# A vision tower with 64 experts on one core: fill by rows, unread products, variance on ScalarE, one gate operation, end by tiles, negated means on VectorE

**Trace summary.** One profiled execution on the slowest core, in us unless ns is written; L12 is line 12 of the kernel. 1 busy time (PEld: TensorE's weight loads), 2 busy tenths in 40 slices (PEclk: granted clock), 3 DMA queues, 4 the chain that ended last, 5 costly groups with the idle time before them and its releaser, 6 DMA issues.

```text
span 234.5 us, 4462 instructions
## 1 busy us (share of the span) xinstructions
PE 163.5 (70%) x1402; PEld 113.3 (48%) x1402; DVE 135.6 (58%) x487; ACT 83.7 (36%) x229; POOL 107.2 (46%) x169
## 2 busy tenths in 40 slices
PE   0888899997999987888988305999998655530000
PEld 0334455664666655656575204888887433320000
DVE  1525646684768898886447781577777422229222
ACT  2010565555256676653552202555554101100000
POOL 4004322225836666675446750133330077777760
PEclk9999999999599999975555555999999999995555
DMA  6999799999998744300000118699742612224421
GB/s 245 390 315 291 231 379 422 425 414 361 389 289 227 225 141 130 117 22 25 22 22 15 35 45 246 170 257 286 249 121 81 192 41 55 56 52 121 118 73 34
DMA packets 29213, 42.96 MB, mean 183 GB/s; under 512 B 2752, under 2 KB 21376, under 8 KB 27904
## 3 DMA queue, kind: packets, MB, share of 16 engines
q1 hardware_dynamic: 26176, 35.27, 45.0%
q0 software_dynamic: 3008, 7.34, 10.6%
HBM read 24.45 MB, written 18.15 MB: 182 GB/s over the span
## 4 chain that ended last, share of the span: by engine, by line
PE 32%; DMA 21%; POOL 14%; issue 10%; DVE 8%; SPq 8%; ACT 3%; POOLq 1%; DVEq 0%; ACTq 0%
POOL X L1097 12%; DMA expert_rows<-EW 10%; DMA XE<-xe 6%; PE bank L583 5%; PE scores L484 5%; PE bank L575 4%; PE scores L473 3%; PE conv_counts L419 3%; DVE go L837 2%; SPq L307 2%; DMA expert_rows<-ys 2%; PE bank L459 2%; PE bank L507 2%; POOL expert_rows L1069 2%; PE scores L596 2%
## 5 line engine op out<-in xcount | busy, mean ns | idle before, releaser
L1097 POOL DMA_INDIRECT X<-expert_rows,slots x32 | 30.6, 956 | 21.8 <-DMA expert_rows<-ys 12.3
L1069 POOL DMA_INDIRECT expert_rows<-xrow,slots x32 | 32.4, 1013 | 14.6 <-issue 8.3
L419 PE MATMUL conv_counts<-X,W 128*128 128x512 f32 x48 | 26.9, 666 | 8.0 <-DVE W L776 6.6
L688 ACT ACTIVATE qm<-bank,bqm,C 128x128 f32<-128x128 f32 x64 | 24.1, 460 | 7.0 <-PE bank L452 7.0
L484 PEld LDWEIGHTS scores<-vg,ST 64*64 64x64 f32 x512 | 19.4, 156 | 10.2 <-issue 10.2
L973 DVE TENSOR_TENSOR hT<-bank,gs 64x256 f32<-64x256 f32 x34 | 14.5, 427 | 15.1 <-ACT gs L745 14.7
L1085 POOL DMA_DIRECT2D expert_rows<-ys x12 | 9.1, 762 | 27.5 <-DVE ys L987 27.5
L484 PE MATMUL scores<-vg,ST 64*64 64x16 f32 x512 | 20.9, 222 | 0.7 <-DVE ST L884 0.2
L1054 POOL TENSOR_TENSOR VE<-MV,EPS 128x3 f32<-128x3 f32 x20 | 4.0, 199 | 36.6 <-issue 15.2
L1055 POOL TENSOR_TENSOR RS<-VE,mhalf 128x3 f32<-128x3 f32 x20 | 17.8, 889 | 1.6
L837 DVE TENSOR_TENSOR go<-scores,vg 64x128 f32<-64x128 f32 x32 | 9.1, 286 | 15.3 <-PE scores L484 15.1
(11 more groups left out here) (129 smaller groups left out, 338.1 us busy)
## 6 DMA issues: line engine op xcount, KB each, us to landing
expert_rows<-EW SPq DMA_DIRECT2D x10, 1024.0 KB, 17.8
X<-xp SPq DMA_DIRECT2D x12, 512.0 KB, 10.8
xb<-expert_rows SPq DMA_DIRECT2D x16, 256.0 KB, 4.1
expert_rows<-ys POOLq DMA_DIRECT2D x12, 256.0 KB, 3.3
EW<-w SPq DMA_DIRECT2D x4, 512.0 KB, 4.3
EW<-wp SPq DMA_DIRECT2D x3, 640.0 KB, 6.4
XE<-xe SPq DMA_DIRECT2D x4, 384.0 KB, 13.0
expert_rows<-ys SPq DMA_DIRECT2D x4, 256.0 KB, 3.0
```

The lines of the kernel that those rows point to most:

```text
L419: mm = nc.tensor.matmul(CONV[:, :], w, x, start=(j == 0), stop=(j == NCH + 1))
L688: nc.scalar.activation(qm[:, t % 2, m], QK[:, 0:P], ACT.Identity, bias=bqm[:, m:m + 1], scale=head[:, m:m + 1])
L1069: pool.indirect_dma_start(buf, bass.IndirectOffsetOnAxis(ap=slots[:, k, t:t + 1], axis=0), xrow[:, t % XR], None).then_inc(sent[t % XR], 16)
L1097: pool.indirect_dma_start(pr[:, t, k], None, buf, bass.IndirectOffsetOnAxis(ap=slots[:, k, t:t + 1], axis=0)).then_inc(pr_in[t // TS], 16)
```

**Old kernel.**

| | us |
|---|---|
| three runs | 239.8, 235.38, 237.4 |
| their median | 237.4 |
| the profiled execution | 236.28 |
| its span, first to last instruction | 234.5 |
| PE busy | 163.5 (70%) |
| DVE busy | 135.6 (58%) |
| POOL busy | 107.2 (46%) |
| ACT busy | 83.7 (36%) |
| mean granted TensorE clock | 0.842 of full speed |

**Task.**

```python
xs = concat([x, right, left, down, up])            # shifted copies of the image
y = conv(xs, conv_w, stride=16) + conv_b           # one 128-vector per patch
y = (y - mean(y)) * rsqrt(var(y) + 1e-3) * gamma + beta
h = y @ dense_w + dense_b
a = layernorm(h)                                   # attention with decay, 8 heads, 16 tokens an image
q, k, v, g = a @ wq.T + bq, a @ wk.T + bk, a @ wv.T + bv, a @ wg.T + bg
h = h + silu(g) * ((q @ k.T / sqrt(D) * decay) @ v)
xf = layernorm(h)
top, e = top_k(sigmoid(xf @ gate_w.T), 2)          # 2 of 64 experts, 256 places each
top = 2.5 * top / sum(top)
buf = zeros((64, 256, 128)).at[e, pos].set(xf)     # rows sent to the experts
ys = (silu(buf @ w1) * (buf @ w3)) @ w2
out = h + (silu(xf @ sw1) * (xf @ sw3)) @ sw2 + sum(ys[e, pos] * top)
```

**Patch.** Six parts in one diff. The fills go by rows of all experts: 16 pieces, each 16 rows of all 64 experts, read from 64 partitions, the lower and the upper half by turns; the first eight (rows below 128 of each expert) are what `send(0)` waits for, the others what `send(1)` waits for. SP waits for two parts of group 1's X only before it begins, and loads group 2 behind two pieces. PE makes products that nobody reads (`idle_product`, 128 x 256 into CONV) where conv has no work left, and twelve behind the count of the rows (TURNOVER). `embed` multiplies by the centring matrix in place of the transpose, so that the result has mean zero, and ACT takes its variance (`y_variance`); `y_stats` is gone from DVE. `attend` writes both halves of the tokens into bank 0, and `gated` is one operation of 128 partitions. At the end DVE adds by tiles, and SP stores the first fourteen tiles in pairs, the last two one by one. DVE computes the negated means (`negated_means`), between `decay_scores` and `choose`.

```diff
-        FILLS = NE * CAP // P // FILLR
+        FILLS = CAP // FILLR
+        FIRST_FILLS = P // FILLR
+        TURNOVER = 12
...
-            for part in range(NL + 1):
+            for part in range(NL - 1):
                 sp.wait_ge(x_in[1][part], 16)
...
-            main = buf[0:NE * CAP].rearrange("(p r) w -> p r w", p=P)
+            main = buf[0:NE * CAP].rearrange("(e r) w -> e r w", e=NE)
             for n in range(FILLS):
-                if n == 1:
+                if n == 2:
                     load_group(2)
-                sp.dma_start(main[:, n * FILLR:(n + 1) * FILLR], fill[:, :, :]).then_inc(filled, 16)
+                half = slice(n % 2 * NE, (n % 2 + 1) * NE)
+                sp.dma_start(main[:, n * FILLR:(n + 1) * FILLR], fill[half]
+                             ).then_inc(filled if n < FIRST_FILLS else filled_rest, 16)
             load_group(3)
...
-            for p in range(NS):
-                sp.wait_ge(fin_ready, p + 1)
-                sp.dma_start(ov[:, p * TS:(p + 1) * TS], h[:, p * TS:(p + 1) * TS]).then_inc(stored, 16)
+            ends = list(range(TS, NT, TS)) + list(range(NT - TS + 1, NT + 1))
+            for first, end in zip([0] + ends, ends):
+                sp.wait_ge(fin_ready, end)
+                sp.dma_start(ov[:, first:end], h[:, first:end]).then_inc(stored, 16)
...
-                nc.tensor.transpose(A[:, 0:P], y, ident)
+                nc.tensor.matmul(A[:, 0:P], y, center, start=True, stop=True)
...
-                        mm = nc.tensor.matmul(S[toks, c, AVC + hh * HD:AVC + (hh + 1) * HD], ST[toks, t % 2, hh],
+                        mm = nc.tensor.matmul(S[toks, 0, AVC + hh * HD:AVC + (hh + 1) * HD], ST[toks, t % 2, hh],
...
+            def idle_product(i, n):
+
+                if i == NT - TG - 1 and n == 0:
+                    pe.wait_ge(yT_ready, NG)
+                nc.tensor.matmul(CONV[:, 0:2 * P], W[:, 0], W[:, 1:3], start=True, stop=True)
             def conv_step(i, n):
                 g, j = (i + 1) // TG + 1, 2 * ((i + 1) % TG) + n
+                if g >= NG:
+                    return idle_product(i, n)
...
                     places(i - 5)
+                if i >= NT:
+                    idle_product(i, 2)
...
             mm.then_inc(count_ps, 1)
+            for n in range(TURNOVER):
+                idle_product(LAST, n)
...
+            def y_variance(t):
+                act.wait_ge(y_ps, t + 1)
+                nc.scalar.activation(ysq[:, :], A[:, 0:P], ACT.Square, scale=P ** -0.5,
+                                     accum_out=MV[:, t % 2, 0, 1:2]).then_inc(ystat, 1)
...
                     norm_h(i - 1)
+                if i + 1 < NT:
+                    y_variance(i + 1)
...
-                for c in range(NTB):
-                    toks = slice(c * TB, (c + 1) * TB)
-                    ins = nc.vector.tensor_tensor(go[toks], S[toks, c, AVC:AVC + P], vg[toks, t % 4, P:2 * P], ALU.mult)
-                ins.then_inc(av_read, 1)
+                nc.vector.tensor_tensor(go[:, :], S[:, 0, AVC:AVC + P], vg[:, t % 4, P:2 * P], ALU.mult
+                                        ).then_inc(av_read, 1)
...
+            def negated_means(i):
+                dve.wait_ge(rs_ready, i + 1)
+                b = i % 2
+                nc.vector.scalar_tensor_tensor(out=NM[:, b, 1:3], in0=MV[:, b, 1:3, 0], scalar=-1.0, in1=RS[:, b, 1:3],
+                                               op0=ALU.mult, op1=ALU.mult).then_inc(nm_ready, 1)
...
-            for p in range(NS):
-                dve.wait_ge(pr_in[p], 16 * TOPK * TS)
-                dve.wait_ge(so_ready, p + 1)
+            for t in range(NT):
+                dve.wait_ge(pr_in[t], 16 * TOPK)
+                dve.wait_ge(so_ready, t // TS + 1)
...
-                for k in (1, 2):
-                    ins = pool.tensor_scalar(NM[:, b, k:k + 1], MV[:, b, k, 0:1], RS[:, b, k:k + 1], -1.0,
-                                             ALU.mult, ALU.mult)
-                ins.then_inc(nm_ready, 1)
...
                 if t == 0:
-                    pool.wait_ge(filled, 16 * FILLS)
+                    pool.wait_ge(filled, 16 * FIRST_FILLS)
                     pool.wait_ge(drop_filled, 16)
+                if t == 1:
+                    pool.wait_ge(filled_rest, 16 * (FILLS - FIRST_FILLS))
```

More of the change, by code:

```diff
@@ L168, in tower @@
         go = sb("go", [P, P])
+        ysq = sb("ysq", [P, P])
         xrow = sb("xrow", [P, XR, P])
@@ L252, in tower @@
             "sh_ps", "shg_ready", "shT_ready", "so_ps", "so_ready"))
-        pr_in = [sem(f"pr_in{n}") for n in range(NS)]
+        pr_in = [sem(f"pr_in{n}") for n in range(NT)]
         fin_ready, stored = sem("fin_ready"), sem("stored")
@@ L287, in turns @@
             return min(max(i - FIRST2 + 1, 0), LAST2 - FIRST2 + 1)
-        FILLS = NE * CAP // P // FILLR
+        FILLS = CAP // FILLR
+        FIRST_FILLS = P // FILLR
         SPARES = NOV * BLK // P // FILLR
         PACE = 6
-        assert FILLS * FILLR * P == NE * CAP and SPARES * FILLR * P == NOV * BLK
+        TURNOVER = 12
+        assert FILLS * FILLR == CAP and SPARES * FILLR * P == NOV * BLK
         def first_blocks(g):
@@ L396, in _ @@
             ov = out.rearrange("(t p) d -> p t d", p=P)
[L397 to L400 removed]
+            ends = list(range(TS, NT, TS)) + list(range(NT - TS + 1, NT + 1))
+            for first, end in zip([0] + ends, ends):
+                sp.wait_ge(fin_ready, end)
+                sp.dma_start(ov[:, first:end], h[:, first:end]).then_inc(stored, 16)
+            sp.wait_ge(stored, 16 * len(ends))
         @block.tensor
@@ L535, in _ @@
             pe.wait_ge(cvec_ready, 1)
+            def idle_product(i, n):
+                if i == NT - TG - 1 and n == 0:
+                    pe.wait_ge(yT_ready, NG)
+                nc.tensor.matmul(CONV[:, 0:2 * P], W[:, 0], W[:, 1:3], start=True, stop=True)
             def conv_step(i, n):
                 g, j = (i + 1) // TG + 1, 2 * ((i + 1) % TG) + n
+                if g >= NG:
+                    return idle_product(i, n)
                 if i == 0:
                     conv(g, n)
-                if g < NG:
-                    conv(g, j)
+                conv(g, j)
             embed(0)
@@ L796, in step @@
                 return steps[0]
-            def y_stats(t):
-                dve.wait_ge(y_ps, t + 1)
-                if t == 0:
-                    dve.wait_ge(ones_set, 1)
-                s = step(nc.vector.bn_stats(stats[:, 0], A[:, 0:P]))
-                dve.wait_ge(dve_step, s)
-                nc.vector.bn_aggr(MV[:, t % 2, 0], stats[:, 0]).then_inc(ystat, 1)
             def choose(t):
@@ L914, in _ @@
                     decay_scores(i - 3)
+                if i <= LAST2:
+                    negated_means(i)
                 if 0 <= i - 5 < NT:
@@ L1003, in _ @@
                     evac_out(n + NB, 0)
-            for p in range(NS):
-                dve.wait_ge(pr_in[p], 16 * TOPK * TS)
-                dve.wait_ge(so_ready, p + 1)
+            for t in range(NT):
+                dve.wait_ge(pr_in[t], 16 * TOPK)
+                dve.wait_ge(so_ready, t // TS + 1)
                 for k in range(TOPK):
-                    for t in range(p * TS, (p + 1) * TS):
-                        ins = nc.vector.scalar_tensor_tensor(out=h[:, t], in0=pr[:, t, k], scalar=pw[:, t, k:k + 1],
-                                                             in1=h[:, t], op0=ALU.mult, op1=ALU.add)
-                        if k < TOPK - 1:
-                            last = step(ins)
+                    ins = nc.vector.scalar_tensor_tensor(out=h[:, t], in0=pr[:, t, k], scalar=pw[:, t, k:k + 1],
+                                                         in1=h[:, t], op0=ALU.mult, op1=ALU.add)
                     if k < TOPK - 1:
-                        dve.wait_ge(dve_step, last)
+                        own(ins)
                 ins.then_inc(fin_ready, 1)
@@ L1098, in _ @@
                         pr[:, t, k], None, buf,
-                        bass.IndirectOffsetOnAxis(ap=slots[:, k, t:t + 1], axis=0)).then_inc(pr_in[t // TS], 16)
+                        bass.IndirectOffsetOnAxis(ap=slots[:, k, t:t + 1], axis=0)).then_inc(pr_in[t], 16)
 def kernel(x, L0_tok_conv_w, L0_tok_conv_b, L0_tok_gamma, L0_tok_beta, L0_tok_dense_w, L0_tok_dense_b,
```

10 lines of the change are left out of this document (4 added, 6 removed).

**After the run.** New time over old: 0.947, so faster.

The changed kernel took 226.34 us, median of four runs (222.97 to 228.68), beside 236.59 for the kernel before (235.38 to 239.8): a ratio of 0.947 with an interval from 0.935 to 0.960, faster by 5%. The forecast was 219.5, in a range from 214 to 239. The profiled execution took 224.56, with a span of 222.7, against 236.28 and 234.5. Single runs of either kernel lie up to 6 us apart; the ratio leaves disturbed runs out, and the experiments show where such differences come from.

A forecast was written before the change was run, and what follows sets the result against it. Two half-clock stretches of stage B were blamed: a stall on the last fill, and DVE-bound steps without conv. Terms -4.8, -0.8, -0.2, -8.0, -1.8, -0.9, -0.55 sum to -17.05 from 236.28, giving 219.2; forecast 219.5, range 214 to 239.

The forecast's parts named there:

- the likeliest case: Whole kernel: all parts work as forecast, 219.5 us, own range 214 to 224; chance 0.45.
- the fills in between: Rival on the fills: pieces run at 287 GB/s, +5.2 instead of -4.8, 229.2 us; chance 0.20.
- Fill by rows: Expert-row fills: last piece lands 1.9 us earlier, stall and slow clock go, -4.8 us; conv steps separately -0.8.
- I take 412: Fill pieces from 64 partitions: assumed to run at 412 GB/s, 1.27 us each, like fills from 128 partitions.
- the sentence on the slack: Group 3's X: lands about 1.5 us before PE wants it; pieces above 1.36 us (385 GB/s) make PE wait.
- Steps without conv: Pipeline after conv: four full-clock steps 20.8 for 20.95, -0.2; four slow steps 19.0 for 26.98 with clock up, -8.0.
- DVE's edits: DVE's steps: gate saves 0.29, variance on ScalarE 0.46, negated means add 0.18; step 0.57 us shorter.
- The drain: Six last sends: shorter attend (1.06 for 1.89), means' 0.51 and 0.2 around them gone, gate 0.29; -1.8 us.
- The first experts: First expert products: clock perhaps still up after TURNOVER's products, between -1.9 and 0, taken as -0.9 us.
- The end: Last DVE group by tiles: 0.65 for 1.26, last store half as large; -0.3 to -0.8, taken as -0.55 us.
- The clock falls all the same: Rival on the steps after conv: TensorE's clock still halves despite unread products, 235.0 us; chance 0.12.
- Half-rate fills: First rival, on the fills: 64-partition pieces run at XE's 209 GB/s, 2.51 us each, 240.0 us; chance 0.23.

The follow-up runs named there:

- experiment 1: Changed kernel with eight wide 128-partition fill pieces, early start kept: 222.61 us; changed kernel with all 16 pieces read from partitions 0 to 63: 242.22 us.
- experiment 5: Kernel before with the whole fill part (pieces by halves, early start): 231.61 us; kernel before with only SP's early start of the fills: 234.49 us.
- experiment 3: Changed kernel without any unread product: 221.96 us; kernel before with only the unread products added: 226.58 us.
- experiments 3 and 4: Changed kernel without unread products: 221.96 us; that with the wide fill: 222.91 us; wide fill with products only from step 16 and behind the count: 219.57 us.
- experiment 2: Changed kernel run again: 220.16, 223.03, 227.9 and 228.78 us; changed kernel with the negated means back on POOL: 228.7 us.
- experiment 7: Changed kernel with wide fill and late unread products, its end put back to pairs: 221.41 us, against 219.57 us by tiles on another chip.

**Why the prediction was right and where its terms were off.**

The sign was right, and so was what happens: the shorter DVE step, the unread products and the end of the stall at the first send take both low stretches out of the clock. The size was not: the 226.34 lie outside the 214 to 224 of the likeliest case, between it and the fills in between (229.2), and within the stated range only because that reached to 239. Of the 17 us of the sum 11.7 came between the profiled executions, and 10.3 between the medians. (The 0.66 for a faster kernel is also a little more than the two cases named for it, 0.45 and 0.20.) By steps, with the forecast's own terms:

- **Fill by rows, -4.8 (with -0.8 for the conv steps, -5.6).** Measured -3.13 to step 11, -3.76 from the first attend on. The step that failed is "I take 412": the pieces ran at 283 GB/s with their neighbours for 14 us and only then at 408, which cost 3.2 us, more than the 1.5 of slack that the early start leaves. The true case was both in turn: a rate near the rivals' first, full rate later. The Trainium skill ("SBUF — State Buffer", "Door 1: The DMA port swizzle") is borne out for a read by the 208 GB/s of experiment 1. XE's 209 did not bear it out: that is a load to 96 partitions. The Trainium skill's section "Can I just issue two DMAs to hit both halves?" (no, +6%) holds here for the first pieces (283 by turns, 286 from one half) and not for the rest, which ran by turns at 408. The stall went from the first send to group 3's X, as the sentence on the slack had feared, at 1.3 us instead of none, in the execution that was profiled; in others it was 0.6 to 3.6. The stall's end is the early start's work (experiment 5), and pieces by turns only take from it. The conv steps came as forecast, 0.1 us shorter each (5.69 for 5.79).
- **Steps without conv, -0.2 and -8.0.** Measured -0.57 and -7.47, and a step of 5.15 for 5.18. The size was right and the reason half right, so this is in part luck. The sum gives the 8.0 to the products, and they do hold the clock, in the kernel before (experiment 3). But the shorter step alone held it for 28 us after conv and was worth as much by the end (experiments 3 and 4): by these executions the changed kernel would have won the 8 us without the products all the same, and where the clock is up each pair of them costs 0.4 us.
- **DVE's edits.** The gate (292 ns for 0.29 us), the means (154 ns for 0.18 us) and, from 48 us to the drain, no wait in front of them were right; the variance is two instructions, 0.5 us, within the 0.2 to 0.8 of the bounds, and hidden.
- **The drain, -1.8.** Measured -1.01. Two terms failed. The means' 0.51 us and the 0.2 around them do not go from POOL's path: 0.09 goes in front of a send, and 0.47 over the whole drain (experiment 2). And the attend's 0.83 and the gate's 0.29 together are worth 0.54, not 1.12: with the means on POOL and the clock up the drain takes 133.36 - 120.77 = 12.59 us, beside 13.13. Whether the attend, the gate or the unread products that stand there make the difference, no run tells.
- **The first experts, -0.9.** Measured -0.23. The products behind the count end before the rows land, PE then waits 1.94 us (131.06 in PE's view), and the clock is at half again in the first rounds. Of the two ends that were given, the worse came.
- **The end, -0.55.** Measured nothing (experiment 7), and 0.5 us more between the last experts and the first gather, which no run here explains.
- **The clock falls all the same** did not come in the steps behind conv. **Half-rate fills** came at the price forecast (242.2 for 240.0), but only from one half.

**What to carry to other kernels.**

Here a DMA that reads 64 partitions ran at half the rate of one of 128 (208 and 412 GB/s), and pieces from both halves by turns, in one queue, came to the full rate only after 14 us; so size whatever needs the first pieces by the half rate, or take all partitions. A TensorE that waits for another engine in each step may lose its clock for the rest of a stage, at a moment that differs between executions (here 8 to 27 us after conv). Two edits for the same stretch did not add up here: test each alone before both are kept. Shorten the other engine's step first, then fill only the stretch in which the clock has been seen to fall, and time such a kernel by many runs, all kernels that are to be compared on one chip. Work removed from an engine in front of an indirect DMA is worth what the DMA's start moves (here 0.09 us), not what the work took (0.5).

**What the runs showed of the hardware that was not expected.**

- Pieces of 64 partitions by turns: 283 GB/s from 20 to 34 us, 408 from 34 to 54; from one half 286 from 20 to 34 us, beside other loads, and 208 from 40 to 54, when only fills are left; wide pieces 376 and 402 in the windows of the pieces by turns.
- In steps of 5.3 us without products, with PE busy for 0.78 to 0.85 of the time from conv's last product to the fall, the clock fell at 85, 88, 102 and 105 us in four executions, 8 to 27 us after that product; in steps of 4.71 us, busy for 0.89 and 0.90, at 103 and 110, 28 us after it. With products in all these steps it never fell behind conv before 116 us, in the drain (six executions).
- Waits of PE of 0.63, 1.07 and 1.32 us near 55 us left the clock up; behind waits of 1.43 (the kernel before with products), 1.82 with 0.47 in front of it, 2.83 and 3.61 it was at half.
- POOL's indirect DMA starts 0.89 us behind the reciprocal with nothing between them, 0.98 with two operations of 0.5 us together between them.
- ACT's sum along a row comes as an instruction of its own, 210 ns behind the 289 of the square.
